# Mixture of experts in a vision tower: five threshold bits per shared block, token lists in quarters, half of the shared blocks after the lists, all gathers ahead of all scatter-adds

## The edit

Five counts instead of three are put between the matmuls of a shared block in the search, two of them inside the second matrix product, so six blocks carry it. Blocks 6 and 7 stand beside the ranking; the lists are made behind them with no shared work between, in four quarters on two one-hot buffers (VectorE makes the first two quarters ahead of the masks of `groups`), in two sides of eight experts, each with its own way through memory. Blocks 8 to 15 follow; their bias and sum move from ScalarE and GpSimd to VectorE and their store to the sync queue. GpSimd gathers experts 0 to 11 into twelve buffers as soon as their lists are there, and 12 to 15 after the last shared block is stored; then it does all 16 scatter-adds. The result buffer of the experts has four parts instead of two, the copies of the indices are gone, and the loops over experts are written out.

```diff
-    BITS, BIT_BLOCKS = 30, 10
+    BITS, PER_BLOCK = 30, 5
+    BIT_BLOCKS, EARLY = BITS // PER_BLOCK, 8
     HALF = CAP // 2
     QUADS = E_ // QE
-    QA = QUADS // 2
-    RC = GC * QA * SEG
+    SIDES, QS = 2, QUADS // 2
+    ES = QS * QE
+    RC = GC * SEG
     QH = QUADS * HI
     CUTS = ((0, 4), (4, 8), (8, GC))
-    RING = 4
+    TOKS, YS = 12, 4
...
                 def load(n, k):
 
-                    after(sp, s["y_sum"], n - 1)
+                    if isinstance(n, int) and n > EARLY + 1:
+                        sp.wait_ge(s["late_sum"], n - EARLY - 1)
+                    else:
+                        after(sp, s["y_sum"], n - 1)
                     sp.dma_start(xT[:, k, :], xfT[:, bass.ds(n * CAP, CAP)]).then_inc(s[f"x_in{k}"], 16)
                     sp.dma_start(h1_s[:, k], h1r[:, bass.ds(n, 1)].rearrange("p i c k -> p (i c) k")).then_inc(s[f"h1_in{k}"], 16)
-                rounds(sp, load, E_, 2)
+                load(0, 0)
+                load(1, 1)
+                two(sp, load, 2, EARLY + 2)
...
-                sp.wait_ge(s["tokT_ready"], 1)
                 pl = places.rearrange("(q k) (h l) -> q h k l", k=QE, l=LO)
-                for q in range(QUADS):
-                    sp.dma_start(pl[q], tokT[q * HI:(q + 1) * HI, :].rearrange("h (k l) -> h k l", l=LO)).then_inc(s["written"], 16)
-                sp.wait_ge(s["written"], 16 * QUADS)
-                sp.dma_start(back[:, :], places[:, 1:1 + CAP]).then_inc(s["back_in"], 16)
-                with sp.Fori(1, E_ // 2) as g:
-                    for k in range(2):
-                        weights(2 * g + k, k)
+                for side in range(SIDES):
+                    sp.wait_ge(s["tokT_ready"], side + 1)
+                    for q in range(QS):
+                        sp.dma_start(pl[QS * side + q], tokT[q * HI:(q + 1) * HI, side, :].rearrange("h (k l) -> h k l", l=LO)).then_inc(s["written"], 16)
+                    sp.wait_ge(s["written"], 16 * QS * (side + 1))
+                    sp.dma_start(back[:, side, :], places[ES * side:ES * (side + 1), 1:1 + CAP]).then_inc(s["back_in"], 16)
+                for n in range(EARLY, E_):
+                    sp.wait_ge(s["late_sum"], n - EARLY + 1)
+                    sp.dma_start(h2r[:, n], y[:, n % 2]).then_inc(s[f"late{n % 2}"], 16)
+                    if n + 2 < E_:
+                        load(n + 2, n % 2)
+                for e in range(2, E_):
+                    weights(e, e % 2)
...
-                def gather(e, k, gates):
-                    pool.wait_ge(s["idx"], e + 1)
-
-                    after(pool, s["tok_Tc"], e - 1)
-                    gate(gates)
+                def gather(e):
+
+                    pool.wait_ge(s["lists_ready"], e // ES + 1)
+                    after(pool, s["tok_Tc"], e - TOKS + 1)
+                    gate(e)
                     for c in range(CC):
-                        pool.indirect_dma_start(out=tok[:, k % 2, c, :], out_offset=None, in_=table[:, :],
-                                                in_offset=bass.IndirectOffsetOnAxis(ap=idx[:, k, c:c + 1], axis=0)).then_inc(s[f"tok_in{k % 2}"], 16)
-
-                def scatter(e, k, gates):
+                        pool.indirect_dma_start(out=tok[:, e % TOKS, c, :], out_offset=None, in_=table[:, :],
+                                                in_offset=bass.IndirectOffsetOnAxis(ap=lists_sb[:, e, c:c + 1], axis=0)).then_inc(s[f"tok_in{e % TOKS}"], 16)
+
+                def scatter(e):
 
                     pool.wait_ge(s["y_ready"], e + 1)
                     after(pool, s["scattered"], 16 * CC * e)
-                    gate(gates)
+                    gate(E_ + e)
                     for c in range(CC):
-                        pool.indirect_dma_start(out=h2[:, :], out_offset=bass.IndirectOffsetOnAxis(ap=idx[:, k, c:c + 1], axis=0),
-                                                in_=y[:, k % 2, c, :], in_offset=None, compute_op=ALU.add).then_inc(s["scattered"], 16)
-
-                def routed(e, k):
-                    gather(e + 1, (k + 1) % RING, 2 * e if not isinstance(e, int) or e > 0 else 1)
-                    if isinstance(e, int) and e == 1:
-
-                        for j in range(2):
-                            pool.wait_ge(s[f"stored{j}"], 16 * (E_ // 2))
-                    if not isinstance(e, int) or e > 0:
-                        scatter(e - 1, (k - 1) % RING, 2 * e + 1)
-                gather(0, 0, 0)
-                rounds(pool, routed, E_, RING)
-                scatter(E_ - 1, (E_ - 1) % RING, 2 * E_)
-
-                pool.wait_ge(s["tok_in0"], 16 * CC * (E_ // 2 + 1))
+                        pool.indirect_dma_start(out=h2[:, :], out_offset=bass.IndirectOffsetOnAxis(ap=lists_sb[:, e, c:c + 1], axis=0),
+                                                in_=y[:, e % YS, c, :], in_offset=None, compute_op=ALU.add).then_inc(s["scattered"], 16)
+                for e in range(TOKS):
+                    gather(e)
+                for j in range(2):
+                    pool.wait_ge(s[f"stored{j}"], 16 * (EARLY // 2))
+                    pool.wait_ge(s[f"late{j}"], 16 * (E_ - EARLY) // 2)
+                for e in range(TOKS, E_):
+                    gather(e)
+                for e in range(E_):
+                    scatter(e)
                 pool.wait_ge(s["scattered"], 16 * CC * E_)
...
@@ -883,27 +895,32 @@
                                                 start=True, stop=True)
                     last.then_inc(s["up"], 1)
 
-                def down(n, w):
+                def chunk(n, w, c):
                     w2 = parts(w)[1]
+                    for j in range(4):
+                        last = nc.tensor.matmul(ps[0:CP, 4 + c // 4, (c % 4) * D:(c % 4 + 1) * D], hT[:, j, c * CP:(c + 1) * CP],
+                                                w2[:, j, :], start=(j == 0), stop=(j == 3))
+                    return last
+
+                def down(n, w, free, taken, between=None):
                     pe.wait_ge(s["gelu"], 4 * n + 4)
 
-                    after(pe, s["y_raw"] if isinstance(n, int) and n <= E_ or not isinstance(n, int) and w is w_s else s["y_b2"],
-                          n if isinstance(n, int) and n <= E_ or not isinstance(n, int) and w is w_s else n - E_)
+                    after(pe, s[free], taken)
                     for c in range(CC):
-                        for j in range(4):
-                            last = nc.tensor.matmul(ps[0:CP, 4 + c // 4, (c % 4) * D:(c % 4 + 1) * D], hT[:, j, c * CP:(c + 1) * CP],
-                                                    w2[:, j, :], start=(j == 0), stop=(j == 3))
+                        last = chunk(n, w, c)
+                        if between and c in (1, 3):
+                            between[c // 2]()
                     last.then_inc(s["down"], 1)
 
-                def shared(n, k, between):
-
-                    pe.wait_ge(s[f"x_in{k}"], 16 * visits(n, k, 2, 2))
+                def shared(n, k, between, free="y_raw", taken=None):
+
+                    pe.wait_ge(s[f"x_in{k}"], 16 * visits(n, k))
                     for m in range(2):
                         up(n, w_s, xT[:, k, :], 2 * m)
                         up(n, w_s, xT[:, k, :], 2 * m + 1)
                         between[m]()
-                    down(n, w_s)
-                    between[2]()
+                    down(n, w_s, free, n if taken is None else taken, between[2:4])
+                    between[4]()
...
                 def bits(n, k):
-                    shared(n, k, [count(3 * n + m) for m in range(3)])
-                assert BITS == 3 * BIT_BLOCKS
+                    shared(n, k, [count(PER_BLOCK * n + m) for m in range(PER_BLOCK)])
                 bits(0, 0)
                 bits(1, 1)
-                with pe.Fori(1, BIT_BLOCKS // 2) as g:
-                    for k in range(2):
-                        bits(2 * g + k, k)
+                two(pe, bits, 2, BIT_BLOCKS)
...
+                def rows(u, c0, c1):
+
+                    pe.wait_ge(s["hots_ready"], u + 1)
+                    if u >= QS:
+                        pe.wait_ge(s["y_raw"], EARLY)
+                    v_lo = hot_lo[:, u % 2].rearrange("p k l (c s) -> p c s (k l)", c=GC)
+                    v_hi = hot_hi[:, u % 2].rearrange("p k h (c s) -> p c s (k h)", c=GC)
+                    bank = 7 if u < QS else 5
+                    for c in range(c0, c1):
+                        for g in range(SEG):
+                            last = nc.tensor.matmul(ps[:, bank, (u % QS) * QE * HI:(u % QS + 1) * QE * HI], v_lo[:, c, g], v_hi[:, c, g],
+                                                    start=(c == 0 and g == 0), stop=(c == GC - 1 and g == SEG - 1))
+                    if c1 == GC:
                         last.then_inc(s["list_mm"], 1)
-                    return f
-
-                def turn_list():
-                    pe.wait_ge(s["list_ready"], 1)
```

(194 more changed lines are left out.)

69 lines of the change are left out of this document (25 added, 44 removed).

## What the kernel has to compute

```python
logits = jnp.einsum('gsd,de->gse', xg, gate_w)
probs = jax.nn.softmax(logits, axis=-1)
flat_probs = probs.transpose(2, 0, 1).reshape(En, T)
scores, tok_idx = jax.lax.top_k(flat_probs, cap)
xf = x.reshape(T, Dn)
toks = xf[tok_idx]
h = jax.nn.gelu(jnp.einsum('ecd,edh->ech', toks, w1) + b1[:, None, :])
y = jnp.einsum('ech,ehd->ecd', h, w2) + b2[:, None, :]
y = y * scores[..., None]
routed = jnp.zeros_like(xf).at[tok_idx.reshape(-1)].add(y.reshape(-1, Dn))
shared = jax.nn.gelu(xf @ sw1 + sb1) @ sw2 + sb2
out = (routed + shared).reshape(Bn, Sn, Dn)
```

## Where the time went without the edit

| what | before |
|---|---|
| median of three runs | 3416.63 us (3412.84 to 3416.71) |
| the profiled execution | 3411.5 us, its span 3409.8 us |
| PE busy | 2207.4 us (65%) |
| DVE busy | 2571.7 us (75%) |
| ACT busy | 1597.2 us (47%) |
| POOL busy | 1707.4 us (50%) |
| first shared matmul of the mixture | 670.9 us from the span's start |
| last step of the search | 793.7 us |
| first gather | 914.3 us |
| last scatter-add issued | 1185.56 us |
| first load of the next layer | 1193.51 us |

### Its profile

One profiled execution on the slowest core, in us unless ns is written; L12 is line 12 of the kernel. 1 busy time (PEld: TensorE's weight loads), 2 busy tenths in 40 slices (PEclk: granted clock), 3 DMA queues, 4 the chain that ended last, 5 costly groups with the idle time before them and its releaser, 6 DMA issues.

```text
span 3409.8 us, 86779 instructions
## 1 busy us (share of the span) xinstructions
PE 2207.4 (65%) x25233; PEld 1703.3 (50%) x25233; DVE 2571.7 (75%) x17978; ACT 1597.2 (47%) x4542; POOL 1707.4 (50%) x4040
## 2 busy tenths in 40 slices
PE   9997776588766555555356566666666666666664
PEld 3444655477756444444244454544554454545443
DVE  0003999656211189898699999999999999999997
ACT  0001222122111133434476777677776777677774
POOL 0001444233388745555356655566556655566554
PEclk9998788698788766555565655556555565555555
DMA  8772222321133301111000000000000000000000
GB/s 342 286 295 83 71 67 69 73 66 57 41 76 69 52 27 31 30 28 30 9 8 8 7 7 8 8 7 7 7 8 8 7 7 8 8 7 7 7 9 8
DMA packets 163833, 166.56 MB, mean 49 GB/s; under 512 B 42949, under 2 KB 148471, under 8 KB 159673
## 3 DMA queue, kind: packets, MB, share of 16 engines
q1 hardware_dynamic: 143393, 146.00, 12.8%
q0 software_dynamic: 17312, 17.92, 2.7%
q10 hardware_dynamic: 3064, 1.86, 0.2%
HBM read 130.51 MB, written 35.18 MB: 49 GB/s over the span
## 4 chain that ended last, share of the span: by engine, by line
DVE 31%; PE 13%; ACT 5%; issue 3%; POOL 0%; DVEq 0%; ACTq 0%; POOLq 0%
PE pr_ps L1485 6%; DVE pr_si L1726 6%; DVE pr_sw L1716 6%; DVE pr_oh_lo L1775 5%; DVE pr_sv L1721 4%; PE pr_ps L1437 3%; PE pr_ps L1494 3%; ACT pr_qs L1548 3%; DVE pr_w_hi L1779 2%; DVE pr_si L1712 1%; DVE pr_oh_hi L1773 1%; DVE pr_sv L1705 1%; DVE pr_cw L1739 1%; DVE pr_w L1777 1%; PE pr_ps L1438 1%
## 5 line engine op out<-in xcount | busy, mean ns | idle before, releaser
L1485 PE MATMUL pr_ps<-pr_w_hi,pr_oh_lo 128*32 128x8 f16 x16640 | 269.1, 205 | 256.5 <-DVE pr_o L1792 239.8
L1485 PEld LDWEIGHTS pr_ps<-pr_w_hi,pr_oh_lo 128*32 128x32 f16 x16640 | 264.5, 158 | 269.2 <-DVE pr_w_hi L1779 255.4
L1607 ACT ACTIVATE pr_apart<-pr_lo,pr_minus 128x256 f16<-128x256 uint16 x780 | 317.3, 495 | 0.0
L1444 PE MATMUL pr_ps<-of_ident,pr_q 128*128 128x128 f32 x260 | 72.3, 434 | 353.7 <-ACT pr_q L1557 353.7
L148 PE MATMUL em_ps<-em_x,em_w 128*128 128x512 f32 x576 | 253.9, 599 | 8.0 <-DMA em_x<-in_x_main 8.0
L1452 PE MATMUL pr_ps<-pr_kblk,pr_qT 128*128 128x256 f32 x520 | 233.9, 628 | 29.6 <-ACT pr_qT L1563 29.6
L1444 PEld LDWEIGHTS pr_ps<-of_ident,pr_q 128*128 128x128 f32 x260 | 46.6, 217 | 377.9 <-issue 347.7
L186 DVE SCALAR_TENSOR_TENSOR em_tokT<-em_ps,em_bias,em_pos 128x512 f32<-128x512 f32 x16 | 12.0, 750 | 260.3 <-PE em_ps L137 251.9
L1452 PEld LDWEIGHTS pr_ps<-pr_kblk,pr_qT 128*128 128x128 f32 x520 | 160.8, 324 | 89.6 <-ACT pr_qT L1563 55.6
L1726 DVE FIND_INDEX8 pr_si<-pr_sv,pr_sw 128x8 uint32<-128x64 f32 x1040 | 203.4, 219 | 0.0
L1712 DVE FIND_INDEX8 pr_si<-pr_sv,pr_s 128x8 uint32<-128x64 f32 x1040 | 203.4, 219 | 0.0
(11 more groups left out here) (321 smaller groups left out, 7502.7 us busy)
## 6 DMA issues: line engine op xcount, KB each, us to landing
em_x<-in_x_main SPq DMA_DIRECT2D x16, 2560.0 KB, 13.6
em_x<-in_x_main SPq DMA_DIRECT2D x16, 1536.0 KB, 7.1
mx_w_e<-in_w_ffn SPq DMA_DIRECT2D x16, 578.0 KB, 3.9
a_x<-h SPq DMA_DIRECT2D x64, 130.0 KB
a_xr<-h SPq DMA_DIRECT2D x64, 130.0 KB
h<-a_h SPq DMA_DIRECT2D x64, 130.0 KB
em_x<-in_x_main SPq DMA_DIRECT2D x16, 512.0 KB, 3.9
h<-em_tok POOLq DMA_DIRECT2D x16, 260.0 KB, 10.0
```

Of the source, the lines that this page charges most:

```text
L1485: last = nc.tensor.matmul(ps_w[g * 32:(g + 1) * 32, u * HI * SPLIT:(u + 1) * HI * SPLIT], oh_lo[:, :, c], w_hi[:, :, :, c].rearrange("p a ...
L1607: last = nc.scalar.activation(apart[:, e - e0, :], lo[:, :], ACT.Abs, bias=minus[:, e:e + 1])
```

## A guess before measuring

TensorE was taken to pace the old search and GpSimd the expert loop; after it, VectorE's chain and scatter-adds. Minus 24, plus 65, minus 47 gave minus 6 us, perhaps 2 more: 3409 us, range 3386 to 3432 us.

## On the chip

The edit saved 0.99% of the run time.

The kernel takes 3381.66 us (median of four runs, 3380.35 to 3383.79) where it took 3416.39 us (median of four, 3412.84 to 3416.71) beside it: ratio 0.9901, 95% interval 0.9884 to 0.9918. That is 34.7 us less; 7.4 us less was forecast.

What follows compares the result with a forecast made beforehand.

Steps and rivals of the forecast that it cites:

- minus 24 us in the search: Search: six blocks bound by VectorE's chain take about 96 us instead of 120, if the clock stays near 0.93.
- plus 65 us between search and experts: Between search and experts: late shared blocks, list matmuls and one-hot waits put the experts' start 185 us behind, not 120.
- minus 47 us in the expert loop: Expert loop: 228 us instead of 275, from scatter-adds 11.86 us apart (190 us) starting about 38 us in.
- priced at 11 us: Behind the search: four more shared blocks at about 11 us each, with the wait for the last gelu.
- 38 us into the loop: Expert loop: scatter-adds start when the last gather is done, its buffer being free after the fourth expert.
- an expert was put at 11.5 us of TensorE: Expert loop: TensorE needs about 11.5 us an expert, from 169 us busy for some 16.
- the stall term: Search: GpSimd's sums stall VectorE's candidate now and then (2.28 us instead of 0.16), adding 2 us a block.
- the 96 that were put down: Search: six blocks, each five steps of 2.72 us (13.6 us) plus 2 us of stall, take about 96 us.
- The clock as the way to a slower kernel: Search, lists and first late blocks: an idler TensorE's clock may fall towards half, about 3435 us; slower had chance 0.22.

## Looking back

### Why the prediction had the direction right and the size wrong

The forecast was 3409 us, 7 us faster; measured were 34.7 us. Its sum had three terms: minus 24 us in the search, plus 65 us between search and experts, minus 47 us in the expert loop. The mechanism was right, and so was the last term. The steps that failed are sizes in the first two: a shared block behind the search was priced at 11 us and took 9.1, and 2 us a block were added for GpSimd holding up the search where 0.6 were measured. The two terms missed 13.6 and 11.6 us, nearly all of the difference.

**The main cause of the gain.** The end of the mixture is set by GpSimd, which issues both the gathers of tokens and the scatter-adds of results. Before, each expert had a gather of 6.5 us and a scatter-add of 9.6 us in one queue, 16.3 us together. The change does twelve experts' gathers beside the last lists and the late shared blocks (those that now stand behind the lists), while GpSimd would be idle, and leaves scatter-adds 11.8 us apart at the end. With only the old order put back in the changed kernel it took 3419.0 us instead of 3381.7: the 37.4 us are the whole gain, although the short search, the lists in quarters and the unrolled loops were still there. The new order needs other parts of the change to stand on: the blocks behind the lists, beside which the gathers go, and the buffers.

**The expert loop (minus 47 us forecast, minus 47.6 measured): right, in one number with some luck.** Two numbers carried it. First, scatter-adds with nothing between them come 11.8 us apart, as the last two did before (11.86), since each expert's waits until the one before has landed; issue alone is 9.6 us. The gathers used to fill that wait, so taking 6.5 us of gathers out gains only 4.5 us an expert. Second, the scatter-adds can't start before the last gather, which needs a buffer that the fourth expert gives back: forecast 38 us into the loop, measured 37.5 (969.0 less 931.5). That match is partly luck: an expert was put at 11.5 us of TensorE and takes 9.1 (transposes at 941.95 and 951.03), but TensorE first waits 4.25 us for VectorE's copy of the first tokens, and the last gather itself takes 6.5 us (962.5 to 969.0). With sixteen buffers instead of twelve the wait for a buffer is gone and the kernel takes 3363.7 us, 17.9 us less; in the traces 12.3 us of that lie between the first search step and the end of the last scatter-add.

**The search (minus 24 us forecast, minus 35.6 measured): the stall term was too big.** A search step is a chain of small operations on VectorE with one tiny matmul of TensorE, 2.72 us long where nothing holds it up, and five of them bound a shared block as forecast: in the changed kernel TensorE's tiny matmul waits for VectorE in 23 of the 30 steps. But I added 2 us a block for GpSimd's sums holding up VectorE, from one operation that took 2.28 us instead of 0.16. Over the whole search, the two small operations on the path that can be held up, before and in the changed kernel (busy us, mean ns, idle before):

```profile
L1059 DVE TENSOR_TENSOR mx_cand<-mx_thr,mx_bit 128x1 int32<-128x1 int32 x29 | 14.5, 501 | 11.2 <-DVE mx_thr L1065 11.2
L1065 DVE TENSOR_TENSOR mx_thr<-mx_thr,mx_kept 128x1 f32<-128x1 f32 x30 | 6.9, 230 | 1.0
```

```profile
L1101 DVE TENSOR_TENSOR mx_thr<-mx_thr,mx_kept 128x1 f32<-128x1 f32 x30 | 8.4, 282 | 1.0
...
L1095 DVE TENSOR_TENSOR mx_cand<-mx_thr,mx_bit 128x1 int32<-128x1 int32 x29 | 4.6, 159 | 11.2 <-DVE mx_thr L1101 11.2
```

At 0.158 us for each of the 59, 12 us of the 21.4 are stall in ten blocks before, 1.2 us each; after, under 4 us of 13.0 in six blocks, 0.6 each, where 12 us were forecast. What a stall costs depends on what the sum happens to meet, and a single row was no basis for the mean. Two smaller slips went the same way: six blocks of 13.6 and 2 us make 93.6 us, not the 96 that were put down, and from the first step to the last there are 29 steps, not 30.

**From search to experts (plus 65 us forecast, plus 51.4 measured): the shared blocks behind the search were priced too high.** The forecast was 185 us from the search to the experts, with 42 us of list matmuls and 25 us of waiting for one-hots in it; that leaves 118 us for the ten shared blocks of this stretch. It named 11 us a block. Measured were 172.0 us. The list stage alone, with no shared block in it, took 73.7 us (783.2 to 856.9), 7 us more than the 67; its matmuls:

```profile
L987 PE MATMUL mx_ps<-mx_hot_hi,mx_hot_lo 104*128 104x68 bf16 x320 | 45.5, 323 | 23.3 <-DVE mx_hot_lo L1138 23.3
```

The two blocks beside the ranking took 23.7 us and the eight late ones 74.7, together 98.4 us instead of 118, and that is the miss. A late block takes 9.08 us (890.84 to 899.92) at a granted clock of 1.00 (882 to 931 us):

```profile
890.84 4.62 PE L901 MATMUL mx_ps<-mx_w_s,mx_hT 128*104 128x128 f32 x40 [0.78 <-ACT mx_hT L1055]
895.29 3.85 PE L894 MATMUL mx_ps<-mx_xT,mx_w_s 128*128 128x260 f32 x16
899.92 4.62 PE L901 MATMUL mx_ps<-mx_w_s,mx_hT 128*104 128x128 f32 x40 [0.78 <-ACT mx_hT L1055]
```

With three counts a block instead of five, where only four blocks stand behind the lists, these take 38.1 us, so the price of a block there is about 9.2 us in a second kernel too. No row stands behind the 11 us. The nearest, 98.8 us of busy TensorE for ten blocks of the old search, holds the counts, which a late block doesn't have, and matmuls at the lower clock: in five of the ten blocks the second product took 6.26 us instead of 4.6, each time behind a wait of 2.0 to 2.6 us for VectorE (once, at 690.45 us, it took 4.59 behind such a wait). The 11.5 us an expert came from a loop of the same kind, granted 0.81, and are themselves above its 169 us busy for some 16 experts, 10.6 us each. TensorE in the old search, and in the old expert loop behind a wait for tokens:

```profile
701.75 0.38 PE L923 MATMUL mx_ps<-mx_cnt,mx_of_expert 128*128 128x1 f32 x2 [2.02 <-DVE mx_reach L1060]
...
701.99 6.26 PE L894 MATMUL mx_ps<-mx_w_s,mx_hT 128*104 128x128 f32 x40
```

```profile
1053.51 1.13 PE L1002 MATMUL mx_ps<-mx_ident,mx_tok 104*128 104x104 f32 x5 [5.67 <-DMA mx_tok<-table,mx_idx]
...
1054.43 6.34 PE L894 MATMUL mx_ps<-mx_w_e,mx_hT 128*104 128x128 f32 x40
```

The same 40 matmuls take 6.34 us behind a wait of 5.67 us for tokens, and 4.62 us where the longest wait is 0.78 us. The granted clock (third number from the end) in two windows of the kernel before, of that second product behind the wait and of the next first product:

```profile
1054.00:1061.00 7.00, 7.00 (x46) 6.97 (x45) 1.02 (x4) 0.00 (x0) 5.85 (x4) 0.71 0.34 30
1061.00:1066.00 5.00, 3.46 (x15) 2.33 (x14) 1.94 (x8) 2.77 (x4) 3.82 (x6) 1.00 0.55 143
```

The Trainium skill tells of this in "TensorE: Matmul & The Clock Gate", section "HAM oscillation — how this bites in real kernels": a kernel whose TensorE waits for a DMA in every tile starts every tile at the lower clock. The trace agrees: 0.71 in the 7 us behind the wait of 5.67 us, 1.00 in the 5 us behind them.

**The clock as the way to a slower kernel: it cost little.** The fear was half clock in the search, the lists and the start of the late blocks, and 3435 us. The list matmuls did run low, 0.50 granted from 800 to 860 us, but they had run low before the change too, 0.56 in the first run of 160 (837.3 to 858.2 us): all 320 took 45.5 us where they had taken 41.8. The first late block began low (its 16 first matmuls took 5.94 us instead of 3.85), the others ran at full clock, and the search kept 0.95.

**What the shorter search is worth.** By itself nothing: with five counts a block in the old kernel the search took 83.4 us instead of 118.7 and the kernel 3415.0 instead of 3415.3 us. The matmuls of four shared blocks that had stood in the search stand behind it instead, and the first gather came 242.0 us after the first search step instead of 239.3. In the changed kernel, where the first gather depends on the lists and not on the last shared block, five counts are worth 11.8 us over three (3381.7 against 3393.5), with the experts starting at the same time after the search's first step (255.1 and 254.9 us); the lists are ready 36 us earlier, the gathers start earlier, and the first scatter-add comes 12.4 us earlier.

**Left open.** The gap from the last scatter-add to the next layer's load grew from 6.3 to 8.6 us, and to 10.1 us with the old order put back; no run isolates why. With sixteen buffers three of the 15 steps between scatter-adds took 13.1 to 14.2 us instead of 11.8, and the search began 4.2 us earlier in the trace; no run shows why. The new order was not tried alone in the old kernel, which has neither the buffers nor the blocks behind the lists; with three counts a block, so four late blocks instead of eight, it still gave 21.8 us (3393.5 against 3415.3). The part of the quarters of lists and of the unrolled loops was not tried alone; the old order put back bounds what all the rest together gives at zero or slightly below, ratio 1.0014 to the kernel before.

### What to carry to other kernels

Find the queue that sets the end of a stage, and ask which part of its work can stand where that queue is idle, before shortening what runs beside it: a search that became 35 us shorter gave nothing until the gathers behind it could start earlier. When work is taken out of a queue, look at what it was hiding (here the landing of a scatter-add), and take its price from two such operations in a row. Price matmuls from rows whose neighbours wait as they will after the change, since the same 40 took 4.6 or 6.3 us.

### What the runs showed of the hardware

The issue of an indirect DMA on GpSimd was held up while VectorE ran one kind of operation. In the changed kernel the third indirect DMA of the first gather took 5.60 us instead of 0.98, beside 32 small one-hot operations of VectorE that end 0.1 us before it (timeline of the changed kernel):

```profile
838.20 5.60 POOL L865 DMA_INDIRECT mx_tok<-table,mx_lists  x1 [0.31 <-issue]
838.73 4.95 DVE L1138 TENSOR_SCALAR mx_hot_lo<-mx_lo 104x320 bf16<-104x320 uint16 x32
...
844.11 0.98 POOL L865 DMA_INDIRECT mx_tok<-table,mx_lists  x1 [0.30 <-issue]
```

It took 5.60 us in the traces of three more kernels as well: with the old order put back, with three counts a block and with sixteen buffers. The two indirect DMAs ahead of it took 1.11 and 1.05 us beside VectorE's other one-hot operations, of the same shape but with a second operand (17 in 3.94 us, from 834.87 us). No run takes the 32 operations away, so the cause rests on the two ends falling together. It cost nothing here, since the twelve gathers ended 12 us before the experts began. The Trainium skill tells of such a stall in "SBUF — State Buffer", section "SBUF: two separate sides": GpSimd can't write descriptors while VectorE runs an operation in a two-port mode. The trace agrees in that the DMA's issue ends with the run of VectorE operations, 4.6 us late, and it shows it held through all 32 of them, not let in between two; whether they run in that mode it doesn't show.
